# Feed-forward stage of a graph network kernel: the bias product with 128 rows in place of three

**Profiler page.** The page is one execution under the profiler, slowest core; times in us unless marked ns, Lnnn a source line. Parts: engine busy times, 40 slices in busy tenths (PEclk is TensorE's granted clock), DMA queues, the critical chain, the costliest instruction groups (busy, mean ns, idle before and its releaser), DMA issues.

```text
span 3124.9 us, 55195 instructions
## 1 busy us (share of the span) xinstructions
PE 2998.0 (96%) x18038; PEld 1697.4 (54%) x18038; DVE 1943.2 (62%) x5237; ACT 949.0 (30%) x2112; POOL 78.0 (2%) x169
## 2 busy tenths in 40 slices
PE   6999996999999999999999999999999999988998
PEld 5777774444444444444444444444444444445776
DVE  8999997555555555555555555555566666666676
ACT  5898887111111111111111111111111111116765
POOL 0000000000000000000000000000000000000111
PEclk9999997999999999999999999999999999998999
DMA  4333325222222222122221222212222222211000
GB/s 132 89 87 88 88 82 139 77 85 85 92 79 82 85 79 71 63 71 72 72 72 62 72 72 72 71 63 71 74 84 78 78 84 84 84 38 43 23 25 26
DMA packets 138137, 233.87 MB, mean 75 GB/s; under 512 B 13717, under 2 KB 105988, under 8 KB 138018
## 3 DMA queue, kind: packets, MB, share of 16 engines
q1 hardware_dynamic: 131058, 217.55, 21.4%
q10 hardware_dynamic: 4608, 8.39, 0.8%
q0 software_dynamic: 2352, 6.40, 0.7%
HBM read 186.58 MB, written 45.74 MB: 74 GB/s over the span
## 4 chain that ended last, share of the span: by engine, by line
PE 83%; ACT 10%; DVE 4%; issue 3%; DVEq 0%; DMA 0%; ACTq 0%; SPq 0%; POOL 0%; POOLq 0%
PE bank L1647 66%; ACT tab L1270 8%; PE bank L1605 4%; PE bank L1749 4%; PE bank L1732 4%; PE bank L1595 1%; PE bank L1495 1%; DVE later L812 1%; PE bank L1515 1%; DVE region L779 1%; PE bank L1541 1%; ACT later L1294 0%; PE bank L1535 0%; PE bank L1745 0%; ACT xnb L1288 0%
## 5 line engine op out<-in xcount | busy, mean ns | idle before, releaser
L1647 PE MATMUL bank<-tab,region 128*128 128x512 f16 x9604 | 2142.0, 379 | 17.3 <-DMA region<-adjacency 17.3
L1647 PEld LDWEIGHTS bank<-tab,region 128*128 128x128 fp8e4 x9604 | 940.5, 98 | 1067.6 <-DVE tab L896 19.6
L1270 ACT ACTIVATE tab<-later 128x539 fp8e4<-128x539 uint8 x588 | 336.1, 674 | 1.9 <-DVE later L812 1.9
L779 DVE TENSOR_SCALAR region<-iota_w,src_col,src_w 128x540 bf16<-128x540 int16 x858 | 310.4, 413 | 0.4 <-issue 0.2
L1373 ACT ACTIVATE sd<-mv,eps_c 128x1 f32<-128x1 f32 x196 | 57.7, 295 | 811.2 <-DVE mv L1011 811.2
L1004 DVE SCALAR_TENSOR_TENSOR region<-bank,c_back,later 128x256 f32<-128x256 f32 x196 | 94.8, 484 | 331.5 <-PE bank L1605 331.5
L995 DVE TENSOR_TENSOR region<-bank,region 128x256 f16<-128x256 f32 x196 | 83.2, 425 | 287.4 <-ACT region L1369 287.4
L1369 ACT ACTIVATE region<-bank 128x256 f16<-128x256 f32 x196 | 75.3, 384 | 567.5 <-PE bank L1595 567.5
L1367 ACT ACTIVATE region<-bank 128x256 f32<-128x256 f32 x196 | 75.3, 384 | 305.4 <-PE bank L1647 305.4
L1605 PE MATMUL bank<-later,region 128*128 128x256 f16 x1176 | 160.7, 273 | 0.9 <-DVE region L995 0.9
L1337 ACT ACTIVATE tab<-region,c_write 128x256 f32 (+1 forms) x147 | 74.7, 508 | 268.6 <-DVE region L1020 268.6
(11 more groups left out here) (235 smaller groups left out, 2421.1 us busy)
## 6 DMA issues: line engine op xcount, KB each, us to landing
region<-adjacency SPq DMA_DIRECT2D x196, 784.0 KB, 4.3
adjacency<-tab SPq DMA_DIRECT2D x12, 3136.0 KB, 13.9
region<-in_x POOLq DMA_DIRECT2D x48, 128.0 KB, 2.3
out<-region SPq DMA_DIRECT2D x48, 128.0 KB, 1.7
tab<-in_x SPq DMA_DIRECT2D x5, 1024.0 KB, 11.9
dstf<-in_L_ffn_W ACTq DMA_DIRECT2D x16, 256.0 KB, 2.6
srcf<-in_L_ffn_W ACTq DMA_DIRECT2D x16, 256.0 KB, 2.9
tab<-in_L_ffn_W SPq DMA_DIRECT2D x4, 512.0 KB, 4.9
```

The costliest lines, as they stand in the source:

```text
L779: v.tensor_scalar(hot_s[:, j, :], iota_w[:, 0:WP], src_col[:, ds(first_block[0] + j, 1)], src_w[:, ds(first_block[0] + j, 1)], ALU.is_equa ...
L1270: ins = a.activation(stage[h][:, :, slot, f * LANES:f * LANES + n], counts[:, :, 0:n], ACT.Copy, saturate=False)
L1647: ins = mm(acc[a][:, :], A_s[:, a, m, :], tab[:, here + m, :], start=m == 0, stop=m == T - 1)
```

**Timings so far.**

| what | value |
|---|---|
| time, median of 3 runs | 3126.79 us (3126.16 to 3127.82) |
| time of the profiled execution | 3126.55 us |
| its span | 3124.9 us |
| granted TensorE clock, mean | 0.977 |
| PE busy | 2998.0 us (96%) |
| DVE busy | 1943.2 us (62%) |
| ACT busy | 949.0 us (30%) |
| chain that ended last | PE 83%, ACT 10%, DVE 4%, issue 3% |

**Reference program.**

```python
logits = jnp.mean(x, axis=1) @ Wr + br
...
top_w, top_i = jax.lax.top_k(rw_tok, K)
top_w = jax.nn.softmax(top_w, axis=-1)
xf = x.reshape(N, D)
h = jax.nn.gelu(jnp.einsum('nd,edf->enf', xf, W1) + b1[:, None, :], approximate=False)
y = jnp.einsum('enf,efd->end', h, W2) + b2[:, None, :]
w_dense = jnp.zeros((N, E), x.dtype).at[jnp.arange(N)[:, None], top_i].add(top_w)
out = jnp.einsum('ne,end->nd', w_dense, y).reshape(B, S, D)
out = _layer_norm(out + x, gamma, beta)
```

**Modification.** VectorE now prepares the bias parts in all 128 partitions instead of three. Its last step multiplies with columns 0 to 2 of the identity matrix, which leaves the three parts in partitions 0 to 2 and zeros in the other 125. The product takes all 128 rows of both operands. The number of instructions is the same.

```diff
@@ -1181,7 +1181,7 @@
             w1_low(1)
 
             def b2_rows():
-                few = slice(0, 3)
+                few = slice(0, P)
                 dve.wait_ge(b2_in, 16 * TOP)
                 own.done(v.tensor_scalar(b2c[few], b2_s[few, 0, :], b2_scale[few, 0:1], None, ALU.mult))
                 own.wait()
@@ -1742,7 +1742,7 @@
                     pe.wait_ge(ew_ready, 1)
                 else:
                     pe.wait_ge(y_taken, t - SUP + 1)
-                mm(bank[5 + u][0:r, 0:D], ones_b[0:3, 0:r], b2_part[0:3, 0, :], start=True, stop=False)
+                mm(bank[5 + u][0:r, 0:D], ones_b[:, 0:r], b2_part[:, 0, :], start=True, stop=False)
                 n = 0
                 for f in range(TOP * FC):
                     for b, c in SPLIT:
```

**Predicted.** The prediction took TensorE to bound the feed-forward stage; two gaps of 0.10 us in each of 46 tiles, 9.2 us, would go: 3126.8 - 9.2 = 3117.6 us, with a range of 3115.5 to 3123.0 us.

**Effect.** The kernel needs nearly the same time, 0.34% less.

| | before | after |
|---|---|---|
| time, median of 8 runs | 3127.24 us | 3116.72 us |
| lowest and highest | 3125.06 to 3130.68 us | 3114.78 to 3118.75 us |
| span of the profiled execution | 3124.9 us | 3117.1 us |

The ratio is 0.9966 with a 95% interval of 0.9955 to 0.9977: faster by 0.34%, 7 to 14 us. The time lies 0.9 us under the forecast of 3117.6 us; the medians differ by 10.5 us, where 9.2 us were forecast.

A forecast was written before the change was run, and what follows sets the result against it.

The forecast's parts named there:

- That TensorE bounds the stage, so that its time comes off the end: Feed-forward stage, 2950 to 3000 us: PE busy all 50.00 us, DVE 36.05, ACT 34.49, so time leaving TensorE's order leaves the end.
- That the bias product of three rows has a gap of 0.10 us ahead and one behind: Around each tile's bias product: it starts 0.10 us late, and so does the first of the 24; 0.20 us a tile.
- That the gaps come from the passage between few and all rows, where the load of the stationary operand isn't hidden: At the bias product: passing from 128 rows to three and back leaves loads unhidden; with 128 rows both gaps should go.
- That the waits or the passage from f16 to bf16 could be the cause: Rival at the bias product: one gap of 0.10 us or none goes, 3122.2 to 3126.8 us; chance within 0.2% 0.21.
- That 46 of the 49 tiles count: Feed-forward tiles: some 46 of 49 lie where TensorE is the limit, so 46 x 0.20 = 9.2 us go.
- That VectorE's preparation adds nothing: VectorE's bias preparation: it keeps its instructions and their length along the free axis, so it adds no time.
- That a lower clock under a denser stream was the one way to the slower side: TensorE's stream: a clock falling under the denser stream was the only slower case seen; chance of slower 0.03.

**Why the prediction was right.**

The kernel became faster by 0.34% (3127.24 to 3116.72 us, ratio 0.9955 to 0.9977) because TensorE no longer changes from a product over 128 rows to one over three and back, 49 times. Each of the two changes had held up the next product by 0.10 us: 0.207 us for each tile, over the 45 tiles for which TensorE sets the pace.

The bias product is the one that writes the second bias into a tile's bank of PSUM, ahead of the 24 products of 256 columns that add the rest. The measure below is a stretch of 44 tiles: from the first `up` product (384 columns, first half of the feed-forward stage) behind the first tile's 24 to the first `up` product of the last, short tile. It took 252.45 us before and 243.36 us after. A slot is the time from the start of one product to the start of the next where nothing stands between, 0.11 us for 256 columns.

- **That TensorE bounds the stage, so that its time comes off the end.** Right. From 2950 to 3000 us PE is busy for 50.00 us of 50 both before and after, at a granted clock of 1.00. With the bias product left out altogether the stretch shrank once more, by 0.111 us a tile, so neither VectorE nor ScalarE had become the limit. The whole kernel follows less exactly: without that product the median fell by 1.8 us where the slots come to 4.9 us, a difference that eight and seven runs don't resolve; with a second three-row product beside the first it rose by 5.9 us (4.8 us in the stretch), and with one among the 24 by 16.0 us over the kernel after (13.9 us in the stretch).
- **That the bias product of three rows has a gap of 0.10 us ahead and one behind.** Right, and the size too: forecast 0.20 us a tile, measured 0.207 us. (The prediction has eight `up` products 161 ns apart; its rows give (1.46 - 0.326) / 7 = 162 ns, which moves the due start by 0.01 us.)
- **That the gaps come from the passage between few and all rows, where the load of the stationary operand isn't hidden.** Right on the passage, and the loads change with it. In the trace before, the load of the three-row product and that of the product behind it start together with their own products; after, each starts 0.10 us ahead, under the product before. With a three-row product put between the 12th and 13th of the 24 the two gaps came there too (0.315 us a tile, one slot of 0.11 us and 0.20 us). Two three-row products in a row cost one slot of 0.109 us more, and no third gap. The number of rows acts as a step: with 64 rows in the bias product the kernel took 3126.8 us (3125.9 us before, run beside it) and had both gaps, with 96 rows it took 3117.3 us and had none. The Trainium skill states on its page "TensorEngine Tiling (Array Packing)", under "Key Properties", that a change of the tiling mode, and not of the tile alone, drains the engine. Its section "When to Use Tiling" counts contract dimensions up to 64 as row tiling. The runs agree as far as they go: 64 rows have the gaps and 96 have none. That these products are such a change of mode, and that the 0.10 us is a drain, no run here shows.
- **That the waits or the passage from f16 to bf16 could be the cause.** This was the rival named, for 3122.2 to 3126.8 us. It is out: after the change the waits and the types are the same and the gaps are gone, and the three-row product put in the middle of the 24 had the gaps without a wait or a new bank.
- **That 46 of the 49 tiles count.** Nearly right: 45 do. From the `up` products of the last, short tile on, the chain of waits runs through ScalarE, VectorE and GpSimd; from there to the last tile's bias product it took 12.77 us before and 12.76 us after, though two gaps went from each of the three products between. One tile too many and 0.007 us a tile too little nearly cancel: 46 x 0.20 = 9.2 us, 45 x 0.207 = 9.3 us. The traces show 8.8 us from the first bias product to there, that is 9.1 us for 44 tiles, less 0.3 us that the first tile took more; it ran in part at a granted clock of 0.50 in both.
- **That VectorE's preparation adds nothing.** Off by a little: it took 4.17 us before and 4.29 us after from its first instruction to the next work, 0.12 us more on a path for which TensorE waits once. With the preparation in 128 partitions and the three-row product kept the time was 3125.3 us beside 3125.9 us before, so nothing of it can be seen there.
- **That a lower clock under a denser stream was the one way to the slower side.** It didn't come in the stream: the clock stayed at 1.00 from 2850 us to the end of the dense part. But a fall came at the end, where the prediction had none: in the profiled execution of the kernel after, the last 24 products ran at a clock of about 0.50 and took 4.34 us in place of 2.83 us. PE had been idle for 2.17 us just before, against 1.56 us before the change, because the gaps of the three tiles ahead were gone and the chain that the last tile waits for was as long as ever. The same came without a bias product (4.40 us after 2.49 us of idle time) and did not with 96 rows in it (2.79 us after 2.16 us). In the five traces with 1.22 to 1.56 us of idle time there the clock was at 1.00 throughout the last 24. So the fall may be a price of the change that some executions pay and others don't; one trace of each kernel doesn't show it, and the cause stays open. These 1.5 us, less the 0.5 us by which the execution after reached the first bias product sooner, are why the profiled spans differ by 7.8 us and not by 8.8 us.

The medians differ by 10.5 us, over 1 us more than the gaps explain (9.1 to 9.3 us). That excess lies within the interval of the ratio (7 to 14 us). That the time came within 0.9 us of the forecast is therefore in part luck, while the 0.207 us a tile isn't.

What stays open: whether the engine empties itself at the passage or only holds the load back. Both would give a gap each way, and no run told them apart. The recorded load of the three-row product takes 0.09 us, but it starts together with its product, so the record doesn't show the load itself filling the gap ahead.

**What to carry to other kernels.**

Where TensorE is the limit, look at start to start and not at the busy share: PE read 100% busy while 3.6% of a stretch of 44 tiles (9.1 us of 252) went into gaps beside 44 small products. A product over few rows among products over 128 is best filled up with zero rows (to 96 or 128, the two sizes measured; sizes between 64 and 96 weren't run), or several such products are put next to each other, since the price is paid for each passage and not for each product. Count it only over the tiles for which TensorE's order sets the end.

**What the runs showed of the hardware that was not expected.**

- The row count of a product among products over 128 rows acts as a step and not as a slope: 3 rows and 64 rows have the same gaps (252.45 and 252.54 us for 44 tiles), 96 and 128 rows have none (243.48 and 243.36 us).
- The gaps are counted as busy in PE's record (50.00 us of 50 both before and after). A load that isn't hidden shows in PEld's record as a load that starts together with its own product, ahead of the three-row product also as an idle time (0.30 us at 2961.11 us, put down to issue).
- The clock at the end of the span can differ between executions with nearly the same idle time of PE ahead of it: 24 products of the same shape took 4.34 us after 2.17 us of idle time (128 rows in the bias product) and 2.79 us after 2.16 us (96 rows).
